# Twelve convolution buffers, last stores on ScalarE's queue, a reordered scale for the last product

**Profile.** How to read it: one execution, slowest core, us unless ns; L and a number is a source line. 1 busy time by engine, 2 the same in 40 slices (tenths; PEclk the granted TensorE clock), 3 DMA queues, 4 the chain that set the end, 5 groups by cost and what they waited for, 6 DMA issues and landing times.

```text
span 397.8 us, 5203 instructions
## 1 busy us (share of the span) xinstructions
PE 381.4 (96%) x1959; PEld 291.8 (73%) x1959; DVE 242.7 (61%) x368; ACT 174.4 (44%) x306; POOL 80.2 (20%) x67
## 2 busy tenths in 40 slices
PE   7989999999999999999999999999899999796994
PEld 3766787678888877788888777888687778795341
DVE  2749888646476662464766613749699244336994
ACT  6436698312366552124655610256476200655122
POOL 2001333321122322211233222112232221000000
PEclk9899999999999999999999999999999999999898
DMA  6897564199300000252000003830000699990135
GB/s 201 269 288 251 189 237 135 56 338 135 53 1 0 2 0 0 42 78 41 1 0 2 1 0 60 131 73 2 0 0 2 175 248 164 172 293 5 71 143 211
DMA packets 81960, 40.47 MB, mean 102 GB/s; under 512 B 52344, under 2 KB 72840, under 8 KB 81808
## 3 DMA queue, kind: packets, MB, share of 16 engines
q1 hardware_dynamic: 81760, 39.35, 40.1%
q0 software_dynamic: 176, 0.79, 0.6%
HBM read 26.38 MB, written 13.75 MB: 101 GB/s over the span
## 4 chain that ended last, share of the span: by engine, by line
PE 78%; SPq 7%; DMA 5%; ACT 4%; DVE 3%; issue 2%; POOL 1%; DVEq 0%; ACTq 0%
PE ps L551 36%; PE ps L536 18%; PE ps L534 5%; PE ps L561 5%; PE ps L692 4%; SPq L403 3%; PE ps L675 3%; PE ps L496 3%; DMA stage_sel<-in_sel 2%; DMA x_lo<-edges 2%; DMA lr_b_rows<-lr_b_parts 1%; PE ps L611 1%; PE ps L580 1%; PE ps L510 1%; SPq L420 1%
## 5 line engine op out<-in xcount | busy, mean ns | idle before, releaser
L885 POOL TENSOR_TENSOR h_lo<-a_buf,h_hi 128x512 fp32r<-128x512 f32 (+1 forms) x44 | 57.5, 1307 | 145.3 <-ACT h_hi L792 145.3
L551 PE MATMUL ps<-x_hi,gate_w 128*128 128x512 f32 (+1 forms) x176 | 69.8, 396 | 0.1
L551 PE MATMUL ps<-x_hi,up_w 128*128 128x512 f32 (+1 forms) x176 | 69.7, 396 | 0.1
L551 PE MATMUL ps<-x_lo,gate_w 128*128 128x512 f32 (+1 forms) x176 | 69.6, 395 | 0.0
L536 PE MATMUL ps<-down_w,h_hi 128*128 128x512 f32 (+1 forms) x176 | 69.4, 394 | 0.0
L536 PE MATMUL ps<-down_w,h_lo 128*128 128x512 f32 (+1 forms) x176 | 69.3, 394 | 0.0
L551 PE MATMUL ps<-x_lo,up_w 128*128 128x512 f32 (+1 forms) x176 | 69.3, 394 | 0.0
L1120 DVE TENSOR_TENSOR a_buf<-a_buf,b_buf 128x512 f32<-128x512 f32 (+1 forms) x44 | 54.2, 1232 | 11.9 <-ACT a_buf L842 10.2
L828 ACT ACTIVATE a_buf<-ps,gate_sc 128x512 f32<-128x512 f32 (+1 forms) x44 | 30.2, 687 | 27.8 <-POOL h_lo L885 25.4
L1117 DVE TENSOR_TENSOR b_buf<-ps,b_buf 128x512 f32<-128x512 f32 (+1 forms) x44 | 30.1, 685 | 19.7 <-ACT b_buf L831 15.5
L831 ACT ACTIVATE b_buf<-ps,up_sc 128x512 f32<-128x512 f32 (+1 forms) x44 | 30.2, 686 | 24.7 <-PE ps L551 24.6
(11 more groups left out here) (158 smaller groups left out, 489.0 us busy)
## 6 DMA issues: line engine op xcount, KB each, us to landing
x_nat<-in_x SPq DMA_DIRECT2D x4, 1024.0 KB, 7.4
turned<-x_nat SPq DMA_DIRECT2D x16, 256.0 KB, 3.4
out<-x_nat SPq DMA_DIRECT2D x16, 256.0 KB, 2.3
x_nat<-in_down_q SPq DMA_DIRECT2D x11, 256.0 KB, 3.0
x_nat<-in_gate_q SPq DMA_DIRECT2D x10, 256.0 KB, 7.1
x_nat<-in_up_q SPq DMA_DIRECT2D x10, 256.0 KB, 8.5
edges<-zeros SPq DMA_DIRECT2D x4, 512.0 KB, 9.4
xt<-turned SPq DMA_DIRECT2D x8, 256.0 KB, 3.9
```

The lines of the kernel that those rows point to most:

```text
L551: last = mm(ps[0:k, bank(ic, 2 * m), :], w[:, H * ic + c * k:H * ic + (c + 1) * k], part[:, c, :], start=c == 0 and part is x1_hi, stop=c ...
L885: nc.gpsimd.tensor_tensor(h_lo[0:k, ic, :], a_buf[0:k, ic % 2, :], plain(h_hi[0:k, ic, :]), ALU.subtract).then_inc(h_lo_ready, 1)
```

**Timings so far.**

| what | value |
|---|---|
| median of three runs | 402.64 us |
| the profiled execution, its own time / its span | 399.61 us / 397.8 us |
| TensorE, VectorE, ScalarE, GpSimd busy | 96%, 61%, 44%, 20% |
| convolution step 0 begins on TensorE | 334.61 us |
| SyncE's queue issues the first load of block 7 | 343.54 us |
| reciprocal of the largest value begins / diagonal for `add_input` begins | 365.07 us / 366.03 us |
| VectorE busy in 366.4 to 370.7, 370.7 to 376, 376 to 384 us | 4.26, 5.30, 8.00 us |
| granted TensorE clock in the same three stretches | 0.64, 0.97, 1.00 |
| last output product ends / span ends | about 392.7 us / 397.8 us |

**Task.**

```
x = x + ffn0(cond0(x, cond))     # cond0: per-batch 32x32 mixing by attention over 8 experts
                                 # ffn0: 512 -> 1376 -> 512, 4-bit weights, low-rank parts, silu(g) * u
x = x + ffn1(cond1(x, cond))

def cond1(x):                    # "x2" below is its input
    out = conv1d(x, weight, taps=9, pad=4, groups=4)       # along the 512 places
    return out + (c @ c_weight.T)[:, :, None] + bias[None, :, None]

def ffn1(z, w):                  # 512 x 512, values scaled by the whole tensor's largest
    zs, ws = 448 / max|z|, 448 / max|w|
    out = fp8(clip(z * zs)) @ fp8(clip(w * ws))
    return out * (1 / zs * (1 / ws))
```

**Change tried.** The convolution's blocks have 12 buffers: three of their own, two in each of `x1_hi` and `x1_lo`, three in `lr_b4`, one in each of `a_buf` and `b_buf`. The second half of the rounded weights moves to a tensor of its own, `ffn_late`. Blocks 0 to 11 are loaded ahead of the rounded weights' store. The stores of groups 12 to 15 are issued by ScalarE, ahead of its first eviction of the convolution. The diagonal is made straight behind the reciprocal, from it and a factor kept from the weights; ScalarE makes the output scale. TensorE does nine more products that nobody reads, four ahead of the spreading of the largest value and five behind it. The first tile's steps are 4, 6 and 6 phases in place of 8 and 8. In the last tile of the first layer, the largest weight is taken ahead of the product `a * b` of the same chunk.

```diff
-STEPS = ((8, 8),) * (TILES - 1) + ((8, 4, 4),)
+STEPS = ((4, 6, 6),) + ((8, 8),) * (TILES - 2) + ((8, 4, 4),)
-XT = 7
+XT = 12
...
+        xt = [t[:] for t in xt_own]
+        for wide in (x1_hi, x1_lo):
+            xt += slot_buffers(plain(wide[:]).rearrange("p c t -> p (c t)"), 2)
+        xt += slot_buffers(plain(lr_b4[:]).rearrange("p m n -> p (m n)"), 3)
+        for pair in (a_buf, b_buf):
+            xt += slot_buffers(pair[:].rearrange("p m n -> p (m n)"), 1)
...
+        def store(engine, g, done):
...
             def load(n):
...
+                if n == 0:
                     sp.wait_ge(stored, 3 * 16 * LATE)
+                    sp.wait_ge(q_mm, 2 * TILES * IC)
+                if n == 7:
+                    sp.wait_ge(l_mm, 2 * TILES * IC)
+                if n == 10:
+                    sp.wait_ge(h_lo_ready, TILES * IC)
+                if n >= LATE:
                     sp.wait_ge(stored_late, 3 * 16 * TG)
                     sp.wait_ge(conv_mm, n - XT + 1)
...
+            for n in range(LATE):
+                load(n)
             sp.wait_ge(wq_step, W_STEPS * HC)
             sp.dma_start(ffn_turned ...)
-            for n in range(XT):
-                load(n)
...
-            for j in range(TG):
-                store(LATE + j)
-            for n in range(XT, GROUPS):
+            sp.wait_ge(ffn_stored, 16)
+            load_ffn(0)
+            for n in range(LATE, GROUPS):
                 load(n)
+            sp.wait_ge(down_mm, GROUPS)
+            sp.wait_ge(pd_mm, TILES)
+            load_ffn(1)
...
+            def keep_clock_late(n):
+                for _ in range(n):
+                    mm(ps[:, 7, :], t16[:, 0, 0, :], flat(t16[:, 0, 0:TG, :]), start=True, stop=True)
+            pe.wait_ge(v_ready, TG)
+            keep_clock_late(4)
             spread(x_diag, 6, x_row_mm)
-            pe.wait_ge(ffn_laid, TG * 2 * 16)
+            keep_clock_late(5)
...
-            pe.wait_ge(x_scale_ready, 6)
+            pe.wait_ge(x_scale_ready, 1)
...
+                if n == 0:
+                    pe.wait_ge(ffn_laid, TG * 2 * 16)
...
+            for g in range(LATE, GROUPS):          # ScalarE
+                if g == GROUPS - 1:
+                    act.wait_ge(x2_last, 1)
+                else:
+                    act.wait_ge(x2_ready, g + 1)
+                store(act, g, stored_late)
             for n in range(GROUPS):
                 conv_evict(n)
...
-            act.wait_ge(x_scale_ready, 4)
+            act.wait_ge(x_steps, 1)
+            activation(out_scale, x_max, copy, scale=w_unit).then_inc(out_scale_ready, 1)
...
+                    if t == TILES - 1 and ic == W_SPREAD - 1:
+                        largest_of(w_row_mm, bank(W_SPREAD, 1), w_max, w_steps)
                     dve.wait_ge(silu_ready, n + 1)
                     dve.wait_ge(u_ready, n + 1)
                     v.tensor_tensor(a, a, b, ALU.mult).then_inc(h_ready, 1)
...
-            scale_from(x_row_mm, 6, x_max, x_inv, x_steps)
+            largest_of(x_row_mm, 6, x_max, x_steps)
+            inverse_of(x_max, x_inv, x_steps)
+            v.tensor_scalar(diag[:], ident[:], x_inv, w_unit_inv, ALU.mult, ALU.mult).then_inc(x_scale_ready, 1)
             v.tensor_scalar(x_round, x_inv, FP8_MAX, ROUND_SCALE, ...)
             v.tensor_scalar(x_scale, x_inv, FP8_MAX, None, ALU.mult)
-            v.tensor_scalar(out_scale, x_max, 1.0 / FP8_MAX, None, ALU.mult)
-            v.tensor_scalar(out_scale, out_scale, w_max, 1.0 / FP8_MAX, ...)
-            v.reciprocal(out_inv, out_scale)
-            v.tensor_scalar(diag[:], ident[:], out_inv, None, ALU.mult)
```

More of the change, by code:

```diff
@@ L91, in build @@
         y_buf = sb("y_buf", [P, 2, H], F32)
-        small = sb("small", [P, 10], F32)
+        small = sb("small", [P, 11], F32)
         amax = sb("amax", [P, W_ALL + 1], F32)
@@ L162, in build @@
         q_fp8 = sb("q_fp8", [P, BUFS, 2 * H], BF16, phase2)
+        ffn_late = sb("ffn_late", [P, PHASES // 2, H], BF16, phase2)
         phase2.close()
@@ L168, in plain, with slot_buffers @@
             return ap.bitcast(F32)
[L170 to L177, removed]
+        def slot_buffers(ap, count):
+            parts = CONV_GROUPS + PAIRS
+            return [ap[:, n * parts * P:(n + 1) * parts * P].rearrange("p (s q) -> p s q", q=P) for n in range(count)]
+        xt = [t[:] for t in xt_own]
[4 more added lines that the diff above has]
+            xt += slot_buffers(pair[:].rearrange("p m n -> p (m n)"), 1)
+        w_max, w_inv, x_max, x_inv, w_scale, w_round, x_scale, x_round, out_scale, w_unit, w_unit_inv = (
+            small[:, n:n + 1] for n in range(11))
         ffn_f = mix[:].rearrange("p g q -> p (g q)")
-        ffn_rows = [ffn_f.bitcast(BF16).rearrange("p (f h) -> p f h", h=H),
-                    lr_b4[:].rearrange("p m n -> p (m n)")[:, 0:PHASES // 2 * H // 2].bitcast(BF16).rearrange(
-                        "p (f h) -> p f h", h=H)]
+        ffn_rows = [ffn_f.bitcast(BF16).rearrange("p (f h) -> p f h", h=H), ffn_late[:]]
         ffn_q = agg_b[:, 0:TOKENS // 2].bitcast(BF16)
@@ L257, in build @@
         xmax, x_diag, x_row_mm, x_steps = sem("xmax"), sem("x_diag"), sem("x_row_mm"), sem("x_steps")
-        x_scale_ready = sem("x_scale_ready")
+        x_scale_ready, out_scale_ready = sem("x_scale_ready"), sem("out_scale_ready")
         v_ready, m_ready = sem("v_ready"), sem("m_ready")
@@ L332, in build @@
         row_sb = y_buf[0:B, 0, P:P + S]
+        def store(engine, g, done):
+            t, gi = divmod(g, TG)
+            rows = x_nat[:, g, :].rearrange("p (k n) -> p k n", n=PLACES)
+            engine.dma_start(turned[t].rearrange("p (k g n) -> p k g n", g=TG, n=PLACES)[:, :, gi, :],
+                             rows).then_inc(done, 16)
+            edge = edges[t].rearrange("p (k g n) -> p k g n", g=TG, n=PLACES)[:, :, gi, :]
+            for at, into, of in ((0, 1, 0), (PAD, 0, 1)):
+                engine.dma_start(edge[:, at:at + PAD, into:into + PLACES - 1],
+                                 rows[:, at:at + PAD, of:of + PLACES - 1]).then_inc(done, 16)
         block = ctx.enter_context(nc.Block())
@@ L390, in _ @@
             sp.wait_ge(edge_zero, TILES * 16)
[L392 to L404, removed]
             def load(n):
                 t, j = divmod(n, GB)
-                if n < LATE:
+                batch = slice(j * S, (j + 1) * S)
+                if n == 0:
                     sp.wait_ge(stored, 3 * 16 * LATE)
-                else:
+                    sp.wait_ge(q_mm, 2 * TILES * IC)
[4 more added lines that the diff above has]
+                if n >= LATE:
                     sp.wait_ge(stored_late, 3 * 16 * TG)
-                if n < XT:
-                    sp.wait_ge(q_mm, 2 * TILES * IC)
-                else:
                     sp.wait_ge(conv_mm, n - XT + 1)
-                batch = slice(j * S, (j + 1) * S)
                 sp.dma_start(xt[n % XT][:, 0:CONV_GROUPS, :],
@@ L427, in _ @@
                     sp.dma_start(ffn_f, ffn_w).then_inc(ffn_in, 16)
-                store(g)
+                sp.wait_ge(x2_ready, g + 1)
+                store(sp, g, stored)
+            for n in range(LATE):
+                load(n)
             sp.wait_ge(wq_step, W_STEPS * HC)
@@ L431, in _, with load_ffn @@
                          ffn_q.rearrange("p (c h) -> p c h", h=H)).then_inc(ffn_stored, 16)
-            for n in range(XT):
-                load(n)
[L434 to L437, removed]
+            def load_ffn(half):
+                for q in range(TG):
                     sp.dma_start(ffn_rows[half][q * PLACES:(q + 1) * PLACES],
@@ L847, in _ @@
                         if c == 0:
-                            act.wait_ge(w_steps, 4)
+                            act.wait_ge(w_steps, 6)
                         else:
@@ L865, in _ @@
             magnitude(GROUPS - 1)
-            act.wait_ge(x_scale_ready, 4)
+            act.wait_ge(x_steps, 1)
+            activation(out_scale, x_max, copy, scale=w_unit).then_inc(out_scale_ready, 1)
+            act.wait_ge(out_scale_ready, 1)
             for g in range(GROUPS):
@@ L1040, in diagonal, with largest_of, inverse_of @@
                 v.tensor_scalar(diag[:], ident[:], amax[:, col:col + 1], None, ALU.mult).then_inc(done, 1)
-            def scale_from(row_mm, at, largest, inverse, steps_done):
+            def largest_of(row_mm, at, largest, steps_done):
                 dve.wait_ge(row_mm, 1)
                 v.tensor_reduce(largest, ps[:, at, 0:P], AX_X, ALU.max).then_inc(steps_done, 1)
+            def inverse_of(largest, inverse, steps_done):
                 dve.wait_ge(steps_done, 1)
@@ L1062, in weight_scale @@
             def weight_scale():
-                scale_from(w_row_mm, bank(W_SPREAD, 1), w_max, w_inv, w_steps)
+                inverse_of(w_max, w_inv, w_steps)
                 v.tensor_scalar(w_scale, w_inv, FP8_MAX, None, ALU.mult).then_inc(w_steps, 1)
@@ L1066, in weight_scale @@
```

(11 more changed lines are left out.)

**Outcome.** Change in run time: -1.6%.

The changed kernel took 394.69 us median of four runs (394.42 to 396.44), the kernel before 401.81 us (400.23 to 402.88) beside it. The ratio is 0.9838, 95% interval 0.9805 to 0.9872: 1.6% faster, about 6.5 us of 401.81 (the two medians lie 7.1 us apart). The profiled execution took 394.56 us, its span is 392.5 us, 5.3 us shorter than the profiled span before (397.8 us). So the timed gain is about 1.2 us larger than what the two traces show; the experiments find a part of that.

The account below looks back on a forecast made before the run. The prediction took TensorE as the limit nearly everywhere (96% busy), with only idle or slow stretches to recover. Savings of 3.2 + 1.0 + 1.3 = 5.5 us took 402.64 to 397.1 us, range 394.3 to 401.0.

Parts of the forecast that it names:

- the wait at the convolution: Convolution, steps 6 to 15: waits for block 7 and a later block would vanish, minus 3.2 us.
- both the twelve buffers and the move of the stores: Convolution loads: twelve blocks loaded early and late stores issued elsewhere would together leave no wait, minus 3.2 us.
- the strongest rival: Convolution: ScalarE's stores hang, evictions start late, TensorE lacks PSUM banks; about 7 us added, 404 us; no separate chance given.
- the largest weight's earlier reduction: Largest weight: taken ahead of the product, it would cost TensorE no wait, minus 1.0 us.
- the tail: After the last reduction: TensorE could finish 2.2 us sooner, but VectorE's rounding lets 1.3 us through.
- the nine added products: Tail, around spreading the largest value: they lie in idle time, filling the stretch that left input products at 4.31 us.

**Why the kernel got faster, and what the prediction had right and wrong.**

The main cause is the loads of the convolution. In the kernel before, TensorE waited 2.50 us (2.79 us in a second trace) for the block of step 7. Its load stood in SyncE's queue behind the stores of the last four groups, one of whose issues alone held the queue for 10.41 us, and it was issued only at 343.54 us. With buffers, loads and late stores put back alone, the changed kernel took 398.52 us against 394.69 us, a ratio to the kernel before of 0.9937 in place of 0.9838. About four of the 6.5 us are this part's. Why one issue held the queue that long stays open. The last group's rows were complete only at 336.8 us, so some of the delay was there without it: by the length of the issues behind it (about 2.2 us a group), block 7 would have been issued near 339 us, 4.5 us sooner, an estimate.

**It forecast that the wait at the convolution would go and give 3.2 us: right in kind, too small.** In the profiled pair the stretch from the first convolution product to the last reduction fell from 28.34 to 25.12 us, 3.2 us as forecast. But that trace of the kernel before is one of its fastest executions (span 397.8 us; others were 397.8 to 403.1). In a second trace the stretch was 29.81 us, because behind the wait TensorE's granted clock was 0.55 (next to its 1.2 GHz level) for 3.8 us: eight products took 1.90 us in place of 1.05. With the old loads put back into the changed kernel it was 30.13 us. So the term was mis-sized: 4.7 to 5.0 us where the clock falls, 3.2 us where it does not. The failed step is pricing a wait at its length alone; the slower products added 1.7 us from step 7 to the last reduction (15.96 and 15.95 us in place of 14.22). The Trainium skill, "TensorE: Matmul & The Clock Gate", Part 1, says that the throttled state is the default, at 1.2 GHz, and that activity releases the throttle. Two traces agree that TensorE can be back at that level behind a wait (1.90 and 1.92 us in place of 1.05); in one trace 2.50 us of idle time left the clock at 1.00.

**It credited both the twelve buffers and the move of the stores.** Either is enough without the other: seven buffers with the stores on ScalarE's queue took 395.77 us, twelve buffers with the stores on SyncE's queue 395.47 us, and neither had a wait for a block. What counts is that block 7 need not stand behind the late stores. Both of these kernels kept the second half of the rounded weights behind the convolution's loads, so the share of that reordering is open.

**It named as the strongest rival that ScalarE's stores might hang and hold up its evictions, for 7 us.** The mechanism did occur, only smaller, and cost nothing. Issues on ScalarE's queue stretched to 3.87 us for two, the last ended at 337.43 us, and the first eviction followed 0.13 us later, 4.57 us behind the first convolution product in place of 2.85. The four PSUM banks covered that: TensorE wanted the first one back at 6.23 us. With seven buffers the first eviction began at 6.03 us and TensorE waited 0.37 us for it. The Trainium skill, "DMA: Bandwidth & Descriptors", section "Issuing engines are not separate DMA queues", says that DMAs of all issuing engines interleave on the same 16 engines, so that another queue saves issue time only. The traces agree as far as they go: the second queue moved the standing still from SyncE to ScalarE, whose first eviction came 1.7 us late. With twelve buffers and the stores back on SyncE it began at 2.87 us, two issues there took 4.53 us, and no block came late.

**It gave the largest weight's earlier reduction 1.0 us: right, slightly small.** The wait of 1.1 us is gone, and the stretch from the product that spreads this value to the convolution fell from 53.44 to 52.09 us, 1.35 us, the same in all kernels that have the edit. The edit was not run by itself, so that it alone accounts for the 1.35 us is argued from the wait that went.

**It forecast 1.3 us for the tail: too large.** The measured stretch from the last reduction to the last product fell by 0.53 us (29.75 to 29.22), or 0.34 us against the second trace. It had TensorE's side right: the six input products ended 2.2 us sooner, 0.75 us by the earlier diagonal (past five VectorE operations, not the four that it counted) and 1.47 us by the clock. The step that failed is letting 1.3 us of that through to the end. VectorE sets the pace there: its first rounding began 2.77 us behind the last reduction's start in place of 3.28, 0.51 us sooner, and about that much arrives. TensorE's sooner input products (2.84 in place of 4.31 us) turned into 1.27 us of waiting for rounded values; the second trace of the kernel before, whose input products took 2.81 us, has 1.21 us of such waits. Traces of the old code confirm it from the other side: input products of 2.81 and 4.31 us differ by 1.5 us, the tail by 0.2 us; only at 5.46 us, in the kernel before with its wait filled, did the slowing come through, with a tail of 30.80 us.

**It said that the nine added products lie in idle time and help the clock.** They cost nothing and gave nothing that was measured: without them the kernel took 394.71 us against 394.69 us, and in the one trace the input products stayed at 2.84 us. The shorter chain to the diagonal had already cut TensorE's second idle piece from 1.70 to 0.96 us, which may be why the clock held; that was not isolated, and the old code held its clock there in one of three traces (2.81 us). Nor were the first tile's steps of 4, 6 and 6 phases tried alone.

The stages add up within the traces. Against the first trace of the kernel before, 1.35 us (largest weight), 3.22 us (convolution) and 0.53 us (tail) are 5.1 us of the 5.3 us between the spans. Against the second, 1.35, 4.69 and 0.34 us are 6.4 us. The timed runs are less well covered: the second trace's span, 398.4 us, is still 1.4 us below the median of 11 runs of that kernel (399.8 us). An execution with the clock low both behind the wait and at 5.46 us of input products would come to about 399.6 us (398.4 + 30.80 - 29.56), an estimate; none was traced. How often the clock falls behind the wait was not measured either: filling that wait with ten products in the kernel before gave 400.77 us, a ratio of 0.9981 (0.9956 to 1.0005), and the unchanged kernel gave 0.9979 against itself, so its effect on the median stays open.

The forecast of 397.1 us was 2.4 us high. 0.8 us of that is its starting point (402.64 us, where the median of four is 401.81). The gain was 7.1 us between the medians where 5.5 us were forecast: the convolution gave up to 1.5 us more, the largest weight 0.35 us more, the tail 0.8 to 1.0 us less, and some 0.6 us is placed nowhere. That the total came so close is in part luck, as a term too small and a term too large offset each other.

**What to carry to other kernels.**

When a load comes late, look at what stands ahead of it in its queue before adding buffers: here the load of block 7 needed nothing of the late stores and stood behind them only by program order, and moving the stores or adding buffers each sufficed, both with half of the weights' loads moved behind the blocks. Price a wait of TensorE of 2.5 to 3 us at its length plus, in some executions, about 1.7 us of slower products (15.95 and 15.96 less 14.22), and take more than one trace of the kernel before, since one fast execution can hide that part. Ahead of a stage in which two engines are both nearly full, count only what the one that feeds the other gains (here VectorE's 0.51 us).

**What the hardware showed that was not expected.**

- Idle times of nearly the same length had different ends: after 2.50 us the granted clock stayed at 1.00, after 2.79 us it was 0.55 over the next 3.8 us, after 3.11 us 0.64 over the next 4.8 us. In the tail the old kernel's idle pieces of 1.3 and 1.7 us led to input products of 2.81, 4.31 and 5.46 us in three traces of the same code there.
- One DMA issue of 62 KB held SyncE's queue 10.41 us (10.23 us in the second trace) behind eight issues of the rounded weights; behind four of them two such issues took 4.53 us. Other issues of the same store took 1.0 to 1.2 us.
- The first 280 us differed by up to 1.5 us between executions: the granted clock from 10 to 20 us was 0.83 in five traces and 0.66 in three, and two of these three are the longest.
